# Masks, a bias, two projections and a query spread moved in a two-layer perceiver kernel on one core

## The chip, the cores and the metric

The kernel runs on one core of a Trainium2 chip. The metric is the device time in microseconds of one execution. A core has TensorE (PE, matrix products), VectorE (DVE), ScalarE (ACT), GpSimd (POOL) and the queue engine SyncE (SP). They run on their own and wait for each other by semaphores. The matrix product writes PSUM, of which there are eight banks of 128 x 512 fp32 numbers.

## The reference, cut to what matters

Two batches of 128 rows of width 128 pass six residual steps, each behind a layer norm:

```python
x = x + xattn0(ln(x), ctx)            # softmax(x ctx^T) ctx, ctx: [2, 2048, 128]
x = x + attn0(ln(x), qkv, out)        # 16 heads of 8
x = x + ffn_fp6(ln(x), w, b)          # x and w rounded to a 6-bit grid in blocks of 32
x = x + xattn1(ln(x), ctx, ctx, ...)  # 16 heads; softmax over the QUERIES (axis=1), then @ v
x = x + linear_attn(ln(x), ...)       # relu features, causal cumsum
x = x + moe(ln(x), ...)               # 32 experts, top 8, and a shared one
```

What the change touches:

```python
k = keys @ Wk + bk                      # 2 x 2048 context rows
v = values @ Wv + bv
sm = softmax(einsum('nlhd,nshd->nlhs', q, k) / sqrt(8), axis=1)
attn = einsum('nlhs,nshd->nlhd', sm, v)
# linear attention: for t2 <= t only
q_prime, k_prime = relu(q @ proj), relu(k @ proj)
out[t] = sum_{t2<=t} (q_prime[t].k_prime[t2]) v[t2] / (sum_{t2<=t} q_prime[t].k_prime[t2] + 1e-6)
```

## The kernel before, in words

All six steps are one program, and every engine's order is written out by hand. Wait counts on named semaphores join them.

**Keys and values of the context attention.** The 4096 context rows are eight chunks of 512. `keys(k)` is one fp32 product of 512 columns into bank `K_BANK[k]`. ScalarE copies it out rounded (`k_hi`), TensorE subtracts this part again (`keys_rest`), and ScalarE copies what is left (`k_lo_act`; for chunks 0 and 1 VectorE does it). Chunks 2 to 7 go through this ladder one behind the other, and SyncE stores both parts to memory and loads them back in the layout of the loop. `values(k)` first spreads the bias over the bank with `pick` and `bv_parts` (L1048) and adds four products of 128 columns (L1052); ScalarE copies the bank to `vx`, a part of the tile `big` (`v_copy`, L560). Chunks 3 to 7 of the keys and all values are filled in between the steps of the first attention, of the 6-bit feed-forward step and of the queries. So `keys(3)` stands ahead of the two projections of the first attention (`project_b`, L1227), whose operand `aT` VectorE makes batch by batch (L880). Behind the projections VectorE updates x (L800), takes its variance, normalises and quantises it; TensorE transposes this (L1250), ScalarE copies it (L641), TensorE multiplies (L1257).

**Queries.** For each of four groups g of four heads TensorE makes a product of 256 columns in bank g (L1270). ScalarE writes `ehi`, the part for the odd quarters of the rows (L651), and VectorE `qsel`, sum less `ehi` (L904). Then `qsel` of batch 0 is spread to four heads by a mask column each: `qst[:, 0, g, h, :] = qsel * mask4[h]`. This is done for two groups at once (`hf`), heads 0 and 1 by VectorE (L898), heads 2 and 3 by ScalarE (L657). The first `scores` wait for the spread of their half.

**The loop.** 32 tiles t of 128 context rows, four steps k each. TensorE: `scores(k)` (L1289) into one of six banks, `shift(k)` (L1296), which subtracts the maxima that VectorE made of it (L914), and `apply` (L1308), three tiles later. ScalarE: the exponential, in one instruction for even k (L678), in four with row sums for odd k (L687). GpSimd sums the even ones: `half` (L517), `quart` (L524); VectorE finishes them two tiles later (L919, `z`) and inverts (L932, `rz`). GpSimd multiplies the values with it (`scale_values`, L510, `vs`). The order on GpSimd is `half(t)`, `scale_values(t-1)`, `quart(t)`.

**Linear attention.** Features of head pairs p in bank p (L1359), rectified by ScalarE (p 0, 2, 1, 3; L703) and VectorE (p 4, 6, 5, 7; L969). Then two phases `ph` of pair products (L1370), each into four banks `pair_bank(b, u, ph)`. Each bank is first filled with a large negative number for the future (`forbid_future`, L1363); the rectifying copy then makes a zero of it: ScalarE for u = 0 (L707), VectorE for u = 1 (L974).

## Time and profile before

| | |
|---|---|
| median of 3 runs | 223.82 us (223.39 to 224.0) |
| profiled execution | 223.95 us |
| its span | 222.2 us |
| granted TensorE clock | 1.00 (mean) |
| PE busy | 210.8 us, 95% |
| DVE busy | 168.1 us, 76% |
| ACT busy | 152.6 us, 69% |
| POOL busy | 109.8 us, 49% |

The span is from the first to the last instruction of the profile. An engine's busy time is the time in which one of its instructions was under way. Instructions of one engine overlap at their ends, so the start of the next, and not the duration, tells what one costs in a row. The share of a whole span is an average over parts with different limits.

### The profile page before, as it was taken

To read this page: it belongs to the slowest core of one execution; us is meant where nothing else is said; L and a number is where in the kernel's file an instruction comes from. 1 tells how busy PE (TensorE), PEld (TensorE's weight loads), DVE (VectorE), ACT (ScalarE), POOL (GpSimd) and SP (SyncE) were. 2 spreads that over 40 slices of the span, in tenths; PEclk is the share of its full clock that TensorE was granted. 3 is DMA by queue.
4 is the path that set the end of the run, shared out by engine and by line. 5 is a ranking of instruction groups with operands and counts; after the bars stand their busy time and mean duration, and the time that the engine had idled before them with its cause. 6 is when DMAs were issued, how large, how long until landed. Compare 5 with 4: busy or idle time off the path is not lost.

```text
span 222.2 us, 5247 instructions
## 1 busy us (share of the span) xinstructions
PE 210.8 (95%) x1692; PEld 144.3 (65%) x1692; DVE 168.1 (76%) x389; ACT 152.6 (69%) x684; POOL 109.8 (49%) x168
## 2 busy tenths in 40 slices
PE   7999999999988899999999999999988899999995
PEld 6569962765876455566655565655545478679994
DVE  3385866568558989999999999999985367565664
ACT  2256176538587999999999999999990156343330
POOL 4789138001311687777787777787761430300000
PEclk9999999999999999999999999999999999999999
DMA  5945028907800254496989323330000000000000
GB/s 142 332 110 117 0 73 249 236 17 225 249 3 15 49 137 127 131 215 141 204 170 255 82 76 99 94 96 3 3 3 0 0 3 3 0 0 3 0 0 25
DMA packets 36345, 20.48 MB, mean 92 GB/s; under 512 B 4793, under 2 KB 35166, under 8 KB 36190
## 3 DMA queue, kind: packets, MB, share of 16 engines
q1 hardware_dynamic: 36174, 20.08, 34.6%
q8 instruction: 13, 0.21, 0.4%
q14 instruction: 14, 0.11, 0.2%
q10 hardware_dynamic: 144, 0.07, 0.1%
HBM read 15.55 MB, written 4.33 MB: 89 GB/s over the span
## 4 chain that ended last, share of the span: by engine, by line
PE 42%; POOL 30%; ACT 11%; issue 10%; DVE 3%; DMA 2%; POOLq 1%; SPq 0%; DVEq 0%; ACTq 0%
POOL half L517 16%; POOL quart L524 8%; POOL vs L510 5%; ACT arena L687 4%; PE PS L1432 4%; PE PS L1433 3%; PE PS L1109 3%; PE PS L1074 3%; PE PS L1038 3%; PE PS L1447 3%; PE PS L1208 3%; ACT arena L678 2%; DMA cx<-in_ctx_dram 2%; PE PS L1157 2%; PE PS L1370 2%
## 5 line engine op out<-in xcount | busy, mean ns | idle before, releaser
L914 DVE TENSOR_REDUCE mD<-PS 128x4 fp32r<-128x512 f32 x128 | 82.9, 672 | 4.8 <-PE PS L1289 3.5
L687 ACT ACTIVATE arena<-PS 128x128 f32<-128x128 f32 x256 | 79.1, 474 | 0.0
L687 ACT ACTIVATION_READ_ACCUMULATOR arena<-PS 128x1 f32 x256 | 74.8, 407 | 0.0
L1289 PE MATMUL PS<-qst,kst 128*128 128x512 f32 x128 | 55.2, 434 | 2.4 <-DVE qst L898 1.2
L517 POOL TENSOR_TENSOR half<-arena 128x512 f32<-128x512 f32 x31 | 39.8, 1283 | 27.1 <-ACT arena L678 27.1
L678 ACT ACTIVATE arena<-PS 128x512 f32<-128x512 f32 x64 | 49.9, 779 | 0.0
L1296 PE MATMUL PS<-mD,minus_r 128*128 128x512 f32 x128 | 43.6, 380 | 0.0
L1289 PEld LDWEIGHTS PS<-qst,kst 128*128 128x128 f32 x128 | 23.8, 187 | 25.3 <-ACT arena L687 8.9
L1308 PE MATMUL PS<-arena,vs 128*32 128x256 f32 x512 | 34.3, 385 | 0.8 <-POOL vs L510 0.8
L1296 PEld LDWEIGHTS PS<-mD,minus_r 128*128 128x128 f32 x128 | 24.0, 188 | 3.4 <-DVE mD L914 0.8
L424 POOL TENSOR_TENSOR rstd<-mv,mhalf 128x1 f32<-128x1 f32 x12 | 6.7, 562 | 35.5 <-DVE mv L753 35.5
L1308 PEld LDWEIGHTS PS<-arena,vs 128*32 128x32 f32 x512 | 13.4, 109 | 14.6 <-issue 7.2
L524 POOL TENSOR_TENSOR quart<-half 128x256 f32<-128x256 f32 x31 | 22.6, 730 | 0.1
L727 ACT ACTIVATE arena<-PS,vcol 128x256 f32<-128x256 f32 (+1 forms) x17 | 7.9, 473 | 14.0 <-PE PS L1433 13.9
L510 POOL TENSOR_TENSOR vs<-big,rz 128x128 f32<-128x128 f32 x32 | 13.1, 408 | 4.7 <-DVE rz L932 1.8
L1007 DVE SCALAR_TENSOR_TENSOR arena<-PS,vcol,arena 128x256 f32<-128x256 f32 (+1 forms) x17 | 8.2, 483 | 8.2 <-ACT arena L727 8.2
L919 DVE TENSOR_REDUCE z<-quart 128x8 f32<-128x256 f32 x31 | 12.7, 409 | 0.7 <-POOL quart L524 0.7
L542 ACT COPY xnT<-PS 128x128 f32<-128x128 f32 x10 | 2.4, 270 | 11.0 <-PE PS L1035 10.9
L1432 PE MATMUL PS<-xnT,cxT 128*128 128x256 f32 x32 | 9.8, 387 | 0.0
L1447 PE MATMUL PS<-wd,arena 128*128 128x128 f32 x64 | 9.5, 276 | 0.1
L1433 PE MATMUL PS<-xnT,cxT 128*128 128x256 f32 x32 | 9.5, 379 | 0.0
L484 POOL TENSOR_TENSOR vm<-v,onesm 128x128 f32<-128x128 f32 x16 | 6.7, 460 | 5.0 <-DVE v L861 2.9
(221 smaller groups left out, 350.3 us busy)
## 6 DMA issues: line engine op xcount, KB each, us to landing
kst<-kscr SPq DMA_DIRECT2D x64, 128.0 KB, 2.8
kscr<-khi SPq DMA_DIRECT2D x8, 256.0 KB, 3.1
kscr<-arena SPq DMA_DIRECT2D x8, 256.0 KB, 3.3
cx<-in_ctx_dram SPq DMA_DIRECT2D x4, 256.0 KB, 4.9
cx<-in_ctx_dram SPq DMA_DIRECT2D x1, 1024.0 KB, 7.8
wxq<-in_L_xattn_Wq_dram SPq DMA_DIRECT2D x4, 64.0 KB, 3.5
qst<-qsel SPq DMA_DIRECT2D x16, 16.0 KB
w<-in_L_attn_qkv_w_dram SPq DMA_DIRECT2D x1, 192.0 KB, 3.0
```

What stands on the lines that cost most here:

```text
L510: nc.gpsimd.tensor_tensor(vs[:, t % TSLOTS, :, :].rearrange("p g (h d) -> p (g h) d", h=GH), vx[:, t // NT, t % NT, :].rearrange("p (h d) ...
L517: nc.gpsimd.tensor_tensor(half[:, t % 2, :, :, :], ex[:, t % TSLOTS, 0:G:2, :, 0:T // 2], ex[:, t % TSLOTS, 0:G:2, :, T // 2:T], ALU.add). ...
L524: nc.gpsimd.tensor_tensor(quart[:, t % TSLOTS, :, :, :], half[:, t % 2, :, :, 0:T // 4], half[:, t % 2, :, :, T // 4:T // 2], ALU.add).the ...
L678: nc.scalar.activation(ex[:, t % TSLOTS, k % G, :, :].rearrange("p h t -> p (h t)"), PS[:, k % SBANKS, :], ACT.Exp, scale=SCALE).then_inc( ...
L687: last = nc.scalar.activation(ex[:, t % TSLOTS, k % G, h, :], PS[:, k % SBANKS, T * h:T * h + T], ACT.Exp, scale=SCALE, accum_out=z[:, t % ...
L914: v.tensor_reduce(mD[:, k % MSLOTS, :], PS[:, k % SBANKS, :].rearrange("p (h t) -> p h t", h=GH), AX.X, ALU.max).then_inc(d_max_ready, 1)
L1289: mm(PS[:, k % SBANKS, :], kst[:, t // 2 % KPAIRS, G * (t % 2) + g, :], qst[:, t // NT, g, :, :].rearrange("p h t -> p (h t)"), start=True ...
L1296: mm(PS[:, k % SBANKS, :], minus_r[:, :], mD[:, k % MSLOTS, :, None].broadcast_to([128, GH, T]), start=False, stop=True, skip_group_check= ...
L1308: last = mm(PS[32 * g:32 * g + 32, 6 + t // NT, 2 * T * part:2 * T * part + 2 * T], vs[:, t % TSLOTS, g, :], ex[:, t % TSLOTS, g, 2 * part ...
L1432: mm(PS[0:rows, 2 * (n % 3), 0:B * T], lg_, xf, start=True, stop=True)
L1433: mm(PS[0:rows, 2 * (n % 3), B * T:2 * B * T], lu, xf, start=True, stop=True).then_inc(f_gate_up_ready, 1)
L1447: last = mm(PS[:, 6 + b, 0:D], hh[:, n % 3, T * b:T * b + T] if n else hh[0:I, 0, T * b:T * b + T], wd[:, n - 1, :] if n else wds[:, :], s ...
```

## The change

Five edits in one:

1. `project_b(0)` and `project_b(1)` stand ahead of `keys(3)`.
2. The value bias is no longer made by TensorE (`pick`, `bv_odd`, `bv_parts` go). GpSimd adds it in place to `vx`, one chunk at a time (`bias_values`): chunks 0 to 3 before the loop, 4 to 7 behind `quart` of tiles 3, 6, 9 and 12. `bias_residual(3)` moves to tile 15.
3. The queries are spread one group at a time: heads 0 and 1 by one VectorE multiply with broadcast operands, head 2 by ScalarE, head 3 by GpSimd. The first four `scores` wait for their group alone.
4. In the linear attention the banks of u = 1 get no `forbid_future`. VectorE multiplies them by the 0/1 tile `causal` where it rectified them.
5. The waits are fitted to these.

```diff
+V_BIAS_TILES = [3, 6, 9, 12]
...
-            link(nc.gpsimd.memset(pick[:, :].bitcast(F32), 0.0))
-            link(nc.gpsimd.memset(pick[0:1, :].bitcast(F32), 1.0))
-            link(nc.gpsimd.memset(pick[32:33, :].bitcast(F32), 1.0))
...
+            def bias_values(k):
+                gp.wait_ge(v_rows_ready, k + 1)
+                rows = vx[:, k // 4, 4 * (k % 4):4 * (k % 4) + 4, :]
+                nc.gpsimd.tensor_tensor(rows, rows, rowb[:, RB_XV:RB_XV + 1, :].broadcast_to([128, 4, D]),
+                                        ALU.add).then_inc(v_biased_ready, 1)
+
+            bias_values(0)
             layer_norm(3)
-            gp.wait_ge(xn_ready, 6)
-            bias_residual(3, RB_XO)
+            bias_values(1)
+
+            for g in range(G):
+                gp.wait_ge(d_q_parts_ready, g + 1)
+                nc.gpsimd.tensor_scalar(qst[:, 0, g, 3, :], qsel[:, 0, g, :].bitcast(F32), mask4[:, 3:4], None,
+                                        ALU.mult).then_inc(d_queries_pool_ready, 1)
+
+            for k in (2, 3):
+                bias_values(k)
...
                 if t % 4 == 0:
-                    gp.wait_ge(v_rows_ready, t // 4 + 1)
+                    gp.wait_ge(v_biased_ready, t // 4 + 1)
...
+                if t in V_BIAS_TILES:
+                    bias_values(4 + V_BIAS_TILES.index(t))
+                if t == NT - 1:
+                    bias_residual(3, RB_XO)
...
-            def spread_queries(hf):
-                act.wait_ge(d_q_parts_ready, 2 * hf + 2)
-                for h in (2, 3):
-                    nc.scalar.activation(qst[:, 0, 2 * hf:2 * hf + 2, h, :], qsel[:, 0, 2 * hf:2 * hf + 2, :].bitcast(F32),
-                                         ACT.Copy, scale=mask4[:, h:h + 1]).then_inc(d_queries_act_ready, 1)
+            def spread_queries(g):
+                act.wait_ge(d_q_parts_ready, g + 1)
+                nc.scalar.activation(qst[:, 0, g, 2, :], qsel[:, 0, g, :].bitcast(F32),
+                                     ACT.Copy, scale=mask4[:, 2:3]).then_inc(d_queries_act_ready, 1)
 
             queries_high(0)
             queries_high(1)
+            spread_queries(0)
             queries_high(2)
-            spread_queries(0)
+            spread_queries(1)
             queries_high(3)
+            spread_queries(2)
             v_copy(5)
-            spread_queries(1)
+            spread_queries(3)
...
-            v.tensor_scalar(bv_odd[:, :], rowb[:, RB_XV, :], oddq[:, 0:1], None, ALU.mult).then_inc(bv_odd_ready, 1)
-            dve.wait_ge(bv_odd_ready, 1)
-            v.tensor_tensor(bv_parts[:, :], rowb[:, RB_XV, :], bv_odd[:, :].bitcast(F32), ALU.subtract).then_inc(bv_parts_ready, 1)
...
+            for g in range(G):
+                dve.wait_ge(d_q_high_ready, g + 1)
+                v.scalar_tensor_tensor(qsel[:, :, g, :], PS[:, g, 0:B * T].rearrange("p (b t) -> p b t", b=B),
...
+                dve.wait_ge(d_q_parts_ready, g + 1)
+                v.tensor_tensor(qst[:, 0, g, 0:2, :], qsel[:, 0, g:g + 1, :].bitcast(F32).broadcast_to([128, 2, T]),
+                                mask4[:, 0:2, None].broadcast_to([128, 2, T]), ALU.mult).then_inc(d_queries_dve_ready, 1)
...
-                    v.tensor_scalar(pair_rows(b, 1, ph), PS[:, pair_bank(b, 1, ph), :].rearrange("p (h t) -> p h t", h=4),
-                                    0.0, None, ALU.max).then_inc(e_masked_dve_ready, 1)
+                    v.tensor_tensor(pair_rows(b, 1, ph), PS[:, pair_bank(b, 1, ph), :].rearrange("p (h t) -> p h t", h=4),
+                                    causal[:, None, :].broadcast_to([128, 4, T]), ALU.mult).then_inc(e_masked_dve_ready, 1)
...
             def values(k, halves=(0, 1)):
-                if 0 in halves:
-                    mm(PS[:, V_BANK[k], :], pick[:, :], bv_parts[:, None, :].broadcast_to([128, 4, D]),
-                       start=True, stop=False, skip_group_check=True)
                 for half_ in halves:
                     for j in (2 * half_, 2 * half_ + 1):
...
-                                  start=False, stop=True, skip_group_check=True)
+                                  start=True, stop=True)
...
+            project_b(0)
+            project_b(1)
             keys(3)
-            project_b(0)
             pe.wait_ge(wf_quantised, 1)
             nc.tensor.transpose(PS[:, 7, 0:128], wf[:, :], ident[:, :]).then_inc(wT_psum_ready, 1)
-            project_b(1)
             keys(4)
...
                 if k < G:
-                    pe.wait_ge(d_queries_dve_ready, 2 * (g // 2 + 1))
-                    pe.wait_ge(d_queries_act_ready, 2 * (g // 2 + 1))
+                    pe.wait_ge(d_queries_dve_ready, g + 1)
+                    pe.wait_ge(d_queries_act_ready, g + 1)
+                    pe.wait_ge(d_queries_pool_ready, g + 1)
...
-                                  start=False, stop=True, skip_group_check=True)
+                                  start=(u == 1), stop=True, skip_group_check=True)
...
                 pe.wait_ge(e_feat_act_ready, 2 * ph + 2)
-                forbid_future(0, 1, ph)
                 pe.wait_ge(e_feat_dve_ready, 2 * ph + 2)
-                forbid_future(1, 1, ph)
```

TensorE's order from the first attention's last head products to the values of chunk 0, before (`PS<-wT,aT` is a projection, `PS<-cxT,wxk` a key chunk, `PS<-khi,minus_r` its rest, `PS<-bv_parts,pick` the bias):

```order
L1208 MATMUL PS<-arena,vm 32x128 x16
L1038 MATMUL PS<-cxT,wxk 128x512
L1227 MATMUL PS<-wT,aT 128x128
L1232 MATMUL PS<-ident,wf 128x128
L1227 MATMUL PS<-wT,aT 128x128
L1038 MATMUL PS<-cxT,wxk 128x512
L1043 MATMUL PS<-khi,minus_r 128x512
```

and of the changed kernel:

```order
L1212 MATMUL PS<-arena,vm 32x128 x16
L1231 MATMUL PS<-wT,aT 128x128 x2
L1045 MATMUL PS<-cxT,wxk 128x512
L1237 MATMUL PS<-ident,wf 128x128
L1045 MATMUL PS<-cxT,wxk 128x512
L1050 MATMUL PS<-khi,minus_r 128x512
```

Both projections moved ahead of key chunk 3, and only the transpose of `wf` is left between chunks 3 and 4.

VectorE's order from the layer norm of the queries to the first maxima of the loop, before:

```order
L763 TENSOR_SCALAR xn<-x,mv,rstd 128x128 x2
L895 TENSOR_SCALAR vcol_odd<-vcol,oddq 128x4
L904 SCALAR_TENSOR_TENSOR qsel<-PS,vcol,ehi 128x2x128 x2
L898 TENSOR_SCALAR qst<-qsel,mask 128x2x128 x2
L904 SCALAR_TENSOR_TENSOR qsel<-PS,vcol,ehi 128x2x128 x2
L898 TENSOR_SCALAR qst<-qsel,mask 128x2x128 x2
L914 TENSOR_REDUCE mD<-PS 128x4 x11
```

and of the changed kernel:

```order
L907 TENSOR_SCALAR vcol_odd<-vcol,oddq 128x4
L910 SCALAR_TENSOR_TENSOR qsel<-PS,vcol,ehi 128x2x128
L915 TENSOR_TENSOR qst<-qsel,mask 128x256
L910 SCALAR_TENSOR_TENSOR qsel<-PS,vcol,ehi 128x2x128
L915 TENSOR_TENSOR qst<-qsel,mask 128x256
L910 SCALAR_TENSOR_TENSOR qsel<-PS,vcol,ehi 128x2x128
L915 TENSOR_TENSOR qst<-qsel,mask 128x256
L910 SCALAR_TENSOR_TENSOR qsel<-PS,vcol,ehi 128x2x128
L915 TENSOR_TENSOR qst<-qsel,mask 128x256
L921 TENSOR_REDUCE mD<-PS 128x4 x11
```

There are four instructions of each kind in both, but now they alternate, and one spread holds two heads of one group where it held one head of two groups.

GpSimd's order around tile 3 of the loop, before (`half`, `vs` and `quart` of one tile are three rows):

```order
L517 TENSOR_TENSOR half<-arena 128x512
L510 TENSOR_TENSOR vs<-big,rz 128x128
L524 TENSOR_TENSOR quart<-half 128x256
L517 TENSOR_TENSOR half<-arena 128x512
L510 TENSOR_TENSOR vs<-big,rz 128x128
L524 TENSOR_TENSOR quart<-half 128x256
```

and of the changed kernel:

```order
L527 TENSOR_TENSOR half<-arena 128x512
L520 TENSOR_TENSOR vs<-big,rz 128x128
L534 TENSOR_TENSOR quart<-half 128x256
L499 TENSOR_TENSOR big<-big,rowb 128x512
L527 TENSOR_TENSOR half<-arena 128x512
L520 TENSOR_TENSOR vs<-big,rz 128x128
L534 TENSOR_TENSOR quart<-half 128x256
```

One addition of 128x512 stands between two tiles, at four places of the loop.

## Rows read from the trace of the kernel before

**Rows 1.** Window table: stretch, its length, busy us and instructions by engine, clock, DMA.
```profile
55.00:69.30 14.30, 12.96 (x89) 11.45 (x88) 8.58 (x26) 9.26 (x21) 2.61 (x4) 1.00 0.38 109
...
160.00:172.00 12.00, 10.34 (x109) 5.87 (x109) 8.80 (x23) 6.99 (x43) 5.83 (x9) 1.00 0.01 2
```

**Rows 2.** Costliest groups: what, count | busy us, mean ns | idle before.
```profile
L678 ACT ACTIVATE arena<-PS 128x512 f32<-128x512 f32 x64 | 49.9, 779 | 0.0
```

**Rows 3.** Timeline, TensorE, 47 to 55: start us, us, instruction, count.
```profile
47.31 1.12 PE L1038 MATMUL PS<-cxT,wxk 128*128 128x512 f32 x2
...
53.78 0.48 PE L1048 MATMUL PS<-bv_parts,pick 128*128 128x512 f32 x1
54.09 1.05 PE L1052 MATMUL PS<-wxv,cxT 128*128 128x128 f32 x8
```

**Rows 4.** Timeline, VectorE, 47 to 53; in brackets idle before and releaser.
```profile
47.56 0.29 DVE L880 TENSOR_TENSOR aT<-PS,qt 128x128 f32<-128x128 f32 x1
48.69 0.29 DVE L800 TENSOR_TENSOR x<-PS,xb 128x128 f32<-128x128 f32 x1 [0.84 <-PE PS L1227]
...
52.64 0.42 DVE L777 TENSOR_TENSOR qt<-xn,qrc 128x256 f32<-128x256 f32 x1
```

**Rows 5.** Timeline, ScalarE, 55 to 57.5.
```profile
55.42 0.69 ACT L555 ACTIVATE arena<-PS,vcol 128x512 fp32r<-128x512 f32 x1 [0.57 <-PE PS L1043]
56.01 1.12 ACT L560 COPY big<-PS 128x512 f32<-128x512 f32 x2
57.02 0.38 ACT L641 COPY xnT<-PS 128x256 f32<-128x256 f32 x1
```

**Rows 6.** Timeline, all engines, 61 to 70.
```profile
61.38 0.44 ACT L542 COPY xnT<-PS 128x128 f32<-128x128 f32 x2
...
62.67 1.48 ACT L651 ACTIVATE ehi<-PS,vcol_odd,oddq 128x256 fp32r<-128x256 f32 x3 [0.85 <-PE PS L1270]
63.27 0.94 DVE L904 SCALAR_TENSOR_TENSOR qsel<-PS,vcol,ehi 128x256 fp32r<-128x256 f32 x2 [2.13 <-ACT ehi L651]
...
64.24 0.62 DVE L898 TENSOR_SCALAR qst<-qsel,mask 128x256 fp32r<-128x256 f32 x2
...
66.69 1.88 DVE L914 TENSOR_REDUCE mD<-PS 128x4 fp32r<-128x512 f32 x3
...
67.17 0.47 PE L1289 MATMUL PS<-qst,kst 128*128 128x512 f32 x1 [1.20 <-DVE qst L898]
...
68.52 0.46 PE L1296 MATMUL PS<-mD,minus_r 128*128 128x512 f32 x1
...
69.28 0.60 ACT L678 ACTIVATE arena<-PS 128x512 f32<-128x512 f32 x1
```

**Rows 7.** Timelines, GpSimd and VectorE, one tile of the loop.
```profile
83.65 1.29 POOL L517 TENSOR_TENSOR half<-arena 128x512 f32<-128x512 f32 x1 [0.54 <-ACT arena L678]
85.01 0.41 POOL L510 TENSOR_TENSOR vs<-big,rz 128x128 f32<-128x128 f32 x1
85.37 0.73 POOL L524 TENSOR_TENSOR quart<-half 128x256 f32<-128x256 f32 x1
86.70 1.29 POOL L517 TENSOR_TENSOR half<-arena 128x512 f32<-128x512 f32 x1 [0.59 <-ACT arena L678]
...
86.86 0.41 DVE L919 TENSOR_REDUCE z<-quart 128x8 f32<-128x256 f32 x1
```

**Rows 8.** Timelines, linear attention and the masked heads before it.
```profile
178.12 1.20 PE L1363 MATMUL PS<-future_r,minus_r 128*128 128x512 f32 x4
179.25 2.06 PE L1370 MATMUL PS<-big 64*128 64x128 f32 x32
...
163.94 0.63 DVE L939 TENSOR_TENSOR otmp<-PS,mask 128x512 f32<-128x512 f32 x1
...
177.44 2.48 DVE L969 TENSOR_SCALAR big<-PS 128x512 f32<-128x512 f32 x4 [0.97 <-PE PS L1359]
...
183.60 0.69 DVE L974 TENSOR_SCALAR arena<-PS 128x512 f32<-128x512 f32 x1 [1.53 <-PE PS L1370]
```

More of the change, by code:

```diff
@@ L231, in perceiver @@
         v_rows_ready = sem("v_rows_ready")
-        bv_odd_ready = sem("bv_odd_ready")
-        bv_parts_ready = sem("bv_parts_ready")
+        v_biased_ready = sem("v_biased_ready")
         b_q_psum_ready = sem("b_q_psum_ready")
@@ L262, in perceiver @@
         d_queries_act_ready = sem("d_queries_act_ready")
+        d_queries_pool_ready = sem("d_queries_pool_ready")
         d_queries_spread = sem("d_queries_spread")
@@ L895, in _ @@
             v.tensor_scalar(vcol_odd[:, :], vcol[:, V_XQ:V_XQ + G], oddq[:, 0:1], None, ALU.mult).then_inc(consts_dve_ready, 1)
-            def spread_queries(b, hf, heads):
-                for h in heads:
-                    v.tensor_scalar(qst[:, b, 2 * hf:2 * hf + 2, h, :], qsel[:, b, 2 * hf:2 * hf + 2, :].bitcast(F32),
-                                    mask4[:, h:h + 1], None, ALU.mult).then_inc(d_queries_dve_ready, 1)
-            for hf in range(2):
-                for g in (2 * hf, 2 * hf + 1):
-                    dve.wait_ge(d_q_high_ready, g + 1)
-                    v.scalar_tensor_tensor(qsel[:, :, g, :], PS[:, g, 0:B * T].rearrange("p (b t) -> p b t", b=B),
-                                           vcol[:, V_XQ + g:V_XQ + g + 1],
-                                           ehi[:, g, :].bitcast(F32).rearrange("p (b t) -> p b t", b=B),
-                                           ALU.add, ALU.subtract).then_inc(d_q_parts_ready, 1)
-                dve.wait_ge(d_q_parts_ready, 2 * hf + 2)
-                spread_queries(0, hf, (0, 1))
+            for g in range(G):
+                dve.wait_ge(d_q_high_ready, g + 1)
+                v.scalar_tensor_tensor(qsel[:, :, g, :], PS[:, g, 0:B * T].rearrange("p (b t) -> p b t", b=B),
+                                       vcol[:, V_XQ + g:V_XQ + g + 1],
+                                       ehi[:, g, :].bitcast(F32).rearrange("p (b t) -> p b t", b=B),
+                                       ALU.add, ALU.subtract).then_inc(d_q_parts_ready, 1)
+                dve.wait_ge(d_q_parts_ready, g + 1)
+                v.tensor_tensor(qst[:, 0, g, 0:2, :], qsel[:, 0, g:g + 1, :].bitcast(F32).broadcast_to([128, 2, T]),
+                                mask4[:, 0:2, None].broadcast_to([128, 2, T]), ALU.mult).then_inc(d_queries_dve_ready, 1)
             def maxima(k):
```

4 lines of the change are left out of this document (removed).

## The prediction

> **What bounds the kernel now.** I read the window table first, then the costliest groups, then the timelines of the engines ahead of the context attention, in its loop and in the linear attention. The window table shows TensorE busy nearly everywhere, 12.96 of 14.3 us in 55 to 69.3, at a granted clock of 1.00 [rows 1]. Its share alone says little. The groups say more: ScalarE's exponentials of the loop (64 of one form, with 256 of the other between them) sat idle 0.0 us before them [rows 2]. From the first exponential at 69.28 us [rows 6] to the end of the loop ScalarE is never idle. GpSimd's `half` additions, which wait for ScalarE, start 3.05 us apart (83.65 and 86.70 [rows 7]): that is ScalarE's time for one of the 32 tiles. So the program has three parts with different limits: a stretch before 69.28 where dependencies decide, a loop in which only ScalarE's own work counts and whose end follows its start one to one, and the tail after it, in which the chain of waits runs mostly through TensorE. A change is worth what it does to the start of the first exponential, to ScalarE in the loop, and to the tail.
>
> **1. Projections ahead of the key chunk.** Now TensorE starts chunk 3 of the keys at 47.31 and the projection of batch 0 only behind it [rows 3]; its heads had been ready since before that, and batch 1's are ready at 47.56 + 0.29 = 47.85 [rows 4]. VectorE waits 0.84 us for the projection and updates x at 48.69 [rows 4]. Put first, projection 0 is done when VectorE comes free at 47.85, so x is updated at about 47.9: VectorE's chain (variance, layer norm, quantisation) is 0.8 us earlier. But TensorE now has nothing from some 47.5 to 47.9 and starts chunk 3 at about 48.15 instead of 47.31. The order puts the transpose of `wf` and chunk 4 behind it; before, the two projections stood between as well, some 0.22 us each (four matmuls of this size took 1.05 with their end [rows 3]), so chunk 4 starts not 0.84 but about 0.4 us late. From there TensorE and ScalarE feed each other (high part, rest, low part of each chunk) with no slack, and I take 0.37 us through the ladder. Its last step ahead of the values, ScalarE's low part of chunk 5, let TensorE begin them at 53.78 [rows 3]; now at about 54.1.
>
> **2. Value bias off TensorE.** Eight bias matmuls go, each worth 0.31 us of TensorE (53.78 to 54.09 [rows 3]), 2.5 us in sum. The first one pays for the ladder's delay: the values of chunk 0 stood behind it until 54.09; now they start at 54.1 without it. So ScalarE's low part of chunk 7 (55.42), its two value copies (56.01) and the transposed x behind them (57.02 [rows 5]) stay where they were, within 0.1. The 0.8 us that VectorE gained waits there in ScalarE's queue: the transpose is ready some 0.2 us earlier and the copy is not. Edit 1 therefore earns nothing (bounds: 0.3 lost if it costs more than edit 2 gives back, 0.3 gained if ScalarE catches up).
> After 57 us the missing matmuls thin TensorE out. At the layer norm for the queries it transposes batch 0 at once, so ScalarE's two copies of the normalised x (0.44 us in one go from 61.38 [rows 6]) are no longer one behind the other: 0.15 to 0.2 us gained. VectorE loses two small operations where it waited anyway.
>
> **3. Queries spread group by group.** Now: high part of group 0 on ScalarE at 62.67; VectorE's `qsel` 0 and 1 at 63.27 (0.94 for both); the spreads 0.62 for two groups; then the same for groups 2 and 3; so the third scores matmul starts at 67.17, behind it the last value chunk, and the first shift only at 68.52, and the exponential at 69.28 [rows 6]. The maximum it needs was done at about 67.35 (three in 1.88 from 66.69): the shift stood 1.2 us in TensorE's queue, behind the values that waited for the third scores.
> New: with 0.2 us from part 2, `qsel` 0 ends at 63.55. VectorE then alternates a `qsel` (0.48) and a two-head multiply. The latter is a tensor_tensor of 128x256; its nearest row is the quantisation's multiply of the same size, with a broadcast operand too, 0.42 [rows 4]; the spreads that it replaces took 0.31 each [rows 6] and bound it below. I take 0.42. Four pairs of 0.90 and small gaps from 63.07: group 2 is spread at 65.85, group 3 at 66.75. ScalarE does one head of 128 columns per group (0.3) and keeps up. GpSimd does one head; no such operation of it is in the trace, the nearest is its 128x128 `vs` at 0.41 [rows 7], and up to 0.9 each it keeps pace, since the groups come 0.9 apart. So the third scores matmul starts at 65.95 instead of 67.17, the last values run 66.2 to 67.2, and the copy of them on ScalarE is over at 67.8. What is late next is VectorE: it begins its maxima at 66.75 (now 66.69), the first ends at 67.4, the shift runs 67.45 to 67.95, the first exponential starts at 68.0. That is 1.3 us earlier. Bounds: 1.6 if the multiplies cost as little as the old spreads, 0.7 if GpSimd takes 0.9 and the copies on ScalarE get in the way. The next shifts follow VectorE at 0.63 each against ScalarE's 0.76 per step, so ScalarE isn't starved again (maxima: three in 1.88 [rows 6]; steps: four in 3.05 [rows 7]).
>
> **4. Bias additions in GpSimd's loop.** Each is an in-place 128x512 tensor_tensor, the form of `half`, 1.29 us [rows 7]. Two come before the queries (at about 56.7 and 60.6, in GpSimd's waits), two after them, from 66.8 to 69.4; the first `half` comes no sooner than 70.2. Four stand in the loop, behind `quart` of tiles 3, 6, 9 and 12. GpSimd is idle 0.59 us before a `half`. So `half` of the next tile is 0.7 us late, and its `quart` 0.6, since `vs` now finds its reciprocal ready. The `quart` shown ended 85.37 + 0.73 = 86.10 and VectorE's `z` reduction of that tile began at 86.86: 0.76 us of room [rows 7]. The next tile is back in step. `bias_residual(3)` at tile 15 is half as large and delays by less. I take nothing. If 0.1 did spill over, VectorE's lead over ScalarE (the six score banks) hides it. SP's queue is passed by none of this.
>
> **5. Masks of the linear attention.** Of four masking matmuls a phase two go. Phase 0 starts them at 178.12 and the pairs at 179.25, 1.13 us, 0.28 each; phase 1 repeats the same 1.13 [rows 8]. They are on the chain. In phase 1 TensorE waits for nothing: 0.55 gained. In phase 0 the pairs still need VectorE's second feature copy, done at about 178.7 (four in 2.48 from 177.44), so they start near 178.8: 0.45. VectorE's masked copy becomes a multiply from PSUM. Its form is there, `otmp`, 0.63, against 0.69 for the copy that it replaces [rows 8]: no cost. Sum 1.0, bounds 0.7 and 1.1.
>
> **The sum** on the profiled execution, 223.95 us (span 222.2, 1.75 around it): 1.3 + 1.0 = 2.3, so 221.65. The median of the runs is 223.82, 0.13 lower, which gives 221.5. I say 221.6.
>
> **Rivals.**
> A. *VectorE and GpSimd get in each other's way in the spread.* They multiply the same `qsel` at the same time, which the kernel now never does. If each of VectorE's four multiplies waits out one of GpSimd's (0.41), VectorE's maxima start 1.6 us later and the gain before the loop is gone: only part 5 is left, 222.9. Against it: in the loop VectorE's `z` reduction from SBUF keeps its 0.41 (86.86) beside a `half` (86.70) [rows 7].
> The Trainium skill, GPSIMD Engine Reference, section Specifications, says that GpSimd's SBUF interfaces are shared with VectorE and contended when VectorE has two SBUF inputs; the new multiply has two, the old spread had one. No row here shows that pair at once. By that rule the sum would be rival A's, or part of it.
> B. *The loop gets a new bound, slower.* If a bias addition took twice the `half` row, 2.56, GpSimd would be 2.0 us late at `quart`, VectorE 1.25 past its room, four times: 5.0 us lost, 226.7. It decides from 1.86 us for one addition (0.55 exposed each, four times 0.55 being the 2.2 gained). For it: GpSimd has only 0.55 to 0.6 us a tile. Against it: shape, types and engine are `half`'s, and VectorE's lead would hide a part.
> C. *Edit 1 hurts.* The ladder delay isn't paid by edit 2, and everything to the loop is 0.4 late: 222.0.
> D. *The first part isn't bound as I read it*: the last value copies on ScalarE, or the keys from memory, hold the first exponential, and half of 1.3 arrives: 222.3.
> A slower TensorE clock I leave out of the sum: at 10.34 us busy of 12 the clock stayed 1.00 [rows 1], and the thinned stretch will be at about 10.6 of 13.
>
> **Chances.** Forecast 0.70, A 0.11, B 0.04, C 0.07, D 0.08. The forecast's own bounds are 1.4 to 2.7 us gained, 221.1 to 222.4. With C and D inside and A at the edge the range is 221.0 to 222.8, which leaves out B, most of A and the tails. This kernel's measurement tells 0.3% (0.67 us) from nothing. Faster than 223.15: forecast, C, D and most of A, 0.90. Same 0.06. Slower 0.04, B.
>
> **What would show it.** The first exponential near 68.0; the third scores matmul near 66.0 and VectorE's maxima starting where they did; x updated at 47.9 but ScalarE's copy of the transposed x still at 57.0; ScalarE idle 0.0 in the loop with 3.04 us a tile; VectorE waiting under 0.2 us for `quart` of tiles 4, 7, 10, 13; about 0.57 us from the first masking matmul to the pairs in phase 1. Wrong would be: an exponential group with idle time (B), multiplies on VectorE over 0.6 or a GpSimd spread over 0.9 (A), the transposed x copied later than 57.3 (C), a loop that starts at 68.0 and doesn't end 1.3 earlier.

## The result, and the profile after

| | before | after |
|---|---|---|
| median, timed side by side (14 runs each) | 223.43 us (223.03 to 224.05) | 222.87 us (222.44 to 223.44) |
| profiled execution, its span | 223.95, 222.2 us | 222.44, 220.6 us |
| mean granted TensorE clock | 1.00 | 1.00 |
| busy PE, DVE, ACT, POOL | 210.8, 168.1, 152.6, 109.8 us | 208.9, 168.7, 152.1, 121.9 us |

The ratio after to before is 0.9969, with the interval 0.9958 to 0.998. The change is worth about 0.7 us, where the forecast was 2.3 and its own bounds were 1.4 to 2.7. The time of 222.87 lies just outside the range of 221.0 to 222.8. The direction was right. The profiled execution of after is an early one: its first scores of the first attention began at 7.46 us against 7.98 before, where TensorE had waited 0.71 us for a transfer of the context. The change isn't needed for such a difference: masks, a run below that has only one of its edits, far behind this place, is nearly as early. So absolute starts mislead by 0.5 us. I count from the *anchor* instead, the second batch's last products of the heads of the first attention (L1212 here, L1208 before, of the form 32 products `arena,vm`). They stand right ahead of the first place that the change moves. The anchor was at 46.32 before, and is at 45.80 in after. In the other runs it lies between 45.90 (masks) and 46.82 (order).

Three rows of before that are needed here: the anchor, VectorE's normalisation of the second batch for the queries, and the products of the normaliser of the linear attention (start us, us, instruction; in brackets the idle time before it and what ended it):

```profile
46.32 1.06 PE L1208 MATMUL PS<-arena,vm 128*32 128x128 f32 x32
60.66 0.35 DVE L763 TENSOR_SCALAR xn<-x,mv,rstd 128x128 f32<-128x128 f32 x1 [0.44 <-POOL rstd L424]
184.44 1.98 PE L1208 MATMUL PS<-arena,onesm 128*32 128x128 f32 x64
```

The timeline of TensorE after, from the anchor to the first shift and then in the linear attention, in the same form:

```profile
45.80 1.06 PE L1212 MATMUL PS<-arena,vm 128*32 128x128 f32 x32
46.79 1.09 PE L1231 MATMUL PS<-wT,aT 128*128 128x128 f32 x4
...
66.09 0.47 PE L1293 MATMUL PS<-qst,kst 128*128 128x512 f32 x1 [0.35 <-POOL qst L508]
66.94 0.48 PE L1293 MATMUL PS<-qst,kst 128*128 128x512 f32 x1 [0.39 <-POOL qst L508]
67.25 1.05 PE L1056 MATMUL PS<-wxv,cxT 128*128 128x128 f32 x8
68.07 0.46 PE L1300 MATMUL PS<-mD,minus_r 128*128 128x512 f32 x1
...
177.44 0.73 PE L1367 MATMUL PS<-future_r,minus_r 128*128 128x512 f32 x2
178.20 2.06 PE L1374 MATMUL PS<-big 64*128 64x128 f32 x32
180.19 0.73 PE L1367 MATMUL PS<-future_r,minus_r 128*128 128x512 f32 x2
180.85 2.06 PE L1374 MATMUL PS<-big 64*128 64x128 f32 x32
182.93 1.98 PE L1212 MATMUL PS<-arena,onesm 128*32 128x128 f32 x64
```

The timelines of VectorE, ScalarE and GpSimd after, one row at 47 us and the rest between 56 and 69 us:

```profile
47.32 0.29 DVE L815 TENSOR_TENSOR x<-PS,xb 128x128 f32<-128x128 f32 x1
...
60.15 1.28 DVE L778 TENSOR_SCALAR xn<-x,mv,rstd 128x128 f32<-128x128 f32 x1 [0.44 <-POOL rstd L422]
64.09 0.42 DVE L915 TENSOR_TENSOR qst<-qsel,mask 128x256 fp32r<-128x256 f32 x1
66.99 5.48 DVE L921 TENSOR_REDUCE mD<-PS 128x4 fp32r<-128x512 f32 x9
...
56.51 0.39 ACT L655 COPY xnT<-PS 128x256 f32<-128x256 f32 x1
68.35 0.59 ACT L574 COPY big<-PS 128x512 f32<-128x512 f32 x1 [0.82 <-PE PS L1056]
68.83 0.60 ACT L693 ACTIVATE arena<-PS 128x512 f32<-128x512 f32 x1
...
60.09 1.26 POOL L499 TENSOR_TENSOR big<-big,rowb 128x512 f32<-128x512 f32 x1
64.15 3.39 POOL L508 TENSOR_SCALAR qst<-qsel,mask 128x128 fp32r<-128x128 f32 x4 [2.80 <-DVE qsel L910]
```

Two rows of the costliest groups after, ScalarE's exponentials of the even steps and GpSimd's bias additions (busy us, mean ns | idle before them):

```profile
L693 ACT ACTIVATE arena<-PS 128x512 f32<-128x512 f32 x64 | 49.4, 771 | 0.0
...
L499 POOL TENSOR_TENSOR big<-big,rowb 128x512 f32<-128x512 f32 x8 | 10.2, 1279 | 0.6 <-ACT big L574 0.6
```

Three readings follow.

1. **Nothing was gained ahead of the loop.** The first exponential stands 68.83 - 45.80 = 23.03 us behind the anchor. Before it was 69.28 [rows 6] less 46.32 = 22.96. The forecast had 1.3 us less.
2. **The loop isn't longer**, and ScalarE is idle 0.0 us before the exponentials. From the first exponential to the first masking matmul of the linear attention it is 177.44 - 68.83 = 108.61 us, for 178.12 - 69.28 = 108.84 before [rows 6, 8].
3. **The linear attention is shorter.** From the first masking matmul to the products of the normaliser (`arena,onesm`, x64 above) it takes 182.93 - 177.44 = 5.49 us. Before, these began at 184.44, which is 6.32 us behind 178.12 [rows 8]. That is 0.83 us, and about all of the 0.7 us that the timed runs show.

The suspicion stands in the timeline of VectorE after. Its second normalisation of the query layer norm took 1.28 us, for 0.35 before. The same instruction for the other batch took 0.34 in after. It ended with the bias addition beside it on GpSimd (60.15 + 1.28 = 61.43, 60.09 + 1.26 = 61.35). The second suspect is GpSimd's multiply in the spread, 0.84 us each (four in 3.39), with the second and third scores waiting 0.35 and 0.39 us for it.

### The profile page after: what moved, and what is told of

Its sections match the earlier page's. It is cut to its first block, busy times and chain, and to the rows that moved or that the text cites. A ratio compares the mean times of both kernels' runs of the same rounds, so it can differ in the third digit from the quotient of the medians.

```text
span 220.6 us, 5233 instructions
## 1 busy us (share of the span) xinstructions
PE 208.9 (95%) x1680; PEld 142.6 (65%) x1680; DVE 168.7 (76%) x387; ACT 152.1 (69%) x684; POOL 121.9 (55%) x177
## 4 chain that ended last, share of the span: by engine, by line
PE 44%; POOL 32%; issue 11%; ACT 8%; DVE 4%; POOLq 0%; DVEq 0%; ACTq 0%
POOL half L527 15%; POOL quart L534 9%; POOL vs L520 5%; PE PS L1434 4%; PE PS L1065 3%; PE PS L1435 3%; PE PS L1113 3%; PE PS L1078 3%; PE PS L1449 3%; PE PS L1045 3%; ACT arena L702 2%; PE PS L1212 2%; PE PS L1374 2%; PE PS L1161 2%; PE PS L1073 2%
## 5 line engine op out<-in xcount | busy, mean ns | idle before, releaser
L693 ACT ACTIVATE arena<-PS 128x512 f32<-128x512 f32 x64 | 49.4, 771 | 0.0
L499 POOL TENSOR_TENSOR big<-big,rowb 128x512 f32<-128x512 f32 x8 | 10.2, 1279 | 0.6 <-ACT big L574 0.6
```

The lines of the kernel that those rows point to most:

```text
L693: nc.scalar.activation(ex[:, t % TSLOTS, k % G, :, :].rearrange("p h t -> p (h t)"), PS[:, k % SBANKS, :], ACT.Exp, scale=SCALE).then_inc( ...
```

## The experiments

The table gives, for all kernels on which the argument rests, the distance from the anchor to ScalarE's copy of the transposed x and to the first exponential, and the ratio to before where it was timed. Quiet and turned, with one execution each, have a section of their own.

| kernel | transposed x | first exponential | ratio (interval) |
|---|---|---|---|
| before | 10.70 | 22.96 | 1 |
| after | 10.71 | 23.03 | 0.9969 (0.9958 to 0.998) |
| masks | 10.70 | 22.96 | 0.9963 (0.9949 to 0.9977) |
| projection | 11.08 | 23.33 | 1.0022 (1.001 to 1.0034) |
| order | 10.44 | 22.73 | 0.9957 (0.9941 to 0.9973) |
| wait | 10.71 | 22.08 | 0.9933 (0.9919 to 0.9947) |
| three | 10.71 | 23.06 | 0.997 (0.9957 to 0.9984) |
| form | 10.71 | 23.08 | 0.9971 (0.9958 to 0.9984) |
| early | 10.70 | 21.59 | 0.9902 (0.9886 to 0.9918) |
| early_order | 10.45 | 21.32 | 0.9906 (0.9889 to 0.9924) |
| beside | 10.69 | 23.58 | one execution |
| beside1 | 10.70 | 23.16 | one execution |

### Wait: the bias addition behind the normalisation

```diff
             layer_norm(3)
+            gp.wait_ge(xn_ready, 6)
             bias_values(1)
```

> The changed kernel with one wait more: GpSimd begins the bias addition of chunk 1 only when VectorE has normalised both batches of x for the queries. Theory 1 (the addition, running from 60.09, keeps VectorE from its normalise of batch 1, which took 1.28 us there for 0.35 before the change): that normalise is back at 0.35, the queries and the first exponential come 0.9 us earlier, and the time falls by 0.9 us against the changed kernel, to about 1.6 us under the kernel before (ratio 0.993). Rival 1 (the long normalise is an artefact of the profile, or what it delays is hidden behind the value products): the time stays within 0.2 us of the changed kernel, ratio 0.997. Rival 2 (GpSimd's queue, the addition only moved, is now late for the spread of the queries): less than 0.4 us gained, and the first scores wait longer for GpSimd.

VectorE, GpSimd and TensorE in the timeline of this kernel, and ScalarE's last copy of the values and first exponential:

```profile
60.51 0.34 DVE L779 TENSOR_SCALAR xn<-x,mv,rstd 128x128 f32<-128x128 f32 x1 [0.44 <-POOL rstd L422]
60.94 1.27 POOL L499 TENSOR_TENSOR big<-big,rowb 128x512 f32<-128x512 f32 x1 [0.46 <-DVE xn L779]
66.37 0.47 PE L1294 MATMUL PS<-qst,kst 128*128 128x512 f32 x1 [0.39 <-POOL qst L509]
67.48 0.46 PE L1301 MATMUL PS<-mD,minus_r 128*128 128x512 f32 x1
67.76 0.59 ACT L575 COPY big<-PS 128x512 f32<-128x512 f32 x1 [0.81 <-PE PS L1057]
68.24 0.60 ACT L694 ACTIVATE arena<-PS 128x512 f32<-128x512 f32 x1
```

The normalisation is back at 0.34 us, the addition is as long as ever and merely later, and the first exponential comes 23.03 - 22.08 = 0.95 us sooner. The time follows: the ratio falls by 0.0036, 0.8 us. One moved start of one GpSimd instruction gives back 0.95 of the 1.37 us that were missing ahead of the loop.

### Beside and beside1: the same hold, made in the kernel before

The kernel before has no bias additions. Each of these two puts one GpSimd operation of 128x512 on an unused tile (filled once at the start of the program) behind the root of the layer norm, one with two inputs and one with one.

```diff
             layer_norm(3)
+            nc.gpsimd.tensor_tensor(otmp[:, :, :], otmp[:, :, :], otmp[:, :, :], ALU.add)        # beside
+            nc.gpsimd.tensor_scalar(otmp[:, :, :], otmp[:, :, :], 2.0, None, ALU.mult)           # beside1
```

> The kernel before with one GpSimd instruction more, on a tile that nothing reads by then: an in-place addition of 128x512 with both inputs in SBUF, right behind the two reciprocal roots of the queries' layer norm, where the changed kernel has its bias addition. Nothing else of the change is in it. Theory 1 (VectorE's normalise, from SBUF to SBUF with one tensor input, cannot run beside a GpSimd instruction and waits for its end): the normalise of batch 1 takes about 1.28 us for 0.35, and what follows comes 0.9 us later than in the kernel before. Rival (the stretch needs something else of the change, such as the earlier values or the copy that GpSimd waits for): it stays at 0.35.

> As the last, but GpSimd's instruction has one input, a multiply of 128x512 by 2 in place. Theory 1 in its wide form (any GpSimd instruction of that kind holds VectorE's normalise until its end): the normalise of batch 1 takes as long as GpSimd's instruction runs beside it. Narrow form (only a GpSimd instruction with two inputs does): the normalise stays at 0.35. The run also gives GpSimd's time for one input and 512 columns; by its 0.84 us for 128 columns in the spread I expect over 1.5 us.

VectorE and GpSimd, first in beside:

```profile
60.30 1.05 DVE L765 TENSOR_SCALAR xn<-x,mv,rstd 128x128 f32<-128x128 f32 x1 [0.44 <-POOL rstd L424]
60.24 1.04 POOL L502 TENSOR_TENSOR otmp<-otmp 128x512 f32<-128x512 f32 x1
```

and in beside1:

```profile
60.94 0.63 DVE L765 TENSOR_SCALAR xn<-x,mv,rstd 128x128 f32<-128x128 f32 x1 [0.44 <-POOL rstd L424]
60.88 1.50 POOL L502 TENSOR_SCALAR otmp<-otmp 128x512 f32<-128x512 f32 x1
```

Beside shows the hold without anything else of the change: where the GpSimd instruction is 1.04 us long, the normalisation is 1.05, so it waits to the other's end, as it did beside 1.26 us in after. The sizes expected, 1.28 and 0.9 us later behind it, were those of the longer addition: the first exponential is 23.58 - 22.96 = 0.62 us late, in one execution. Beside1 missed in both forms of the theory: next to a one-input instruction of 1.50 us the normalisation took 0.63, neither 0.35 nor until 62.38. It is delayed by 0.28 and not held to the end, and the first exponential is 0.20 late.

### Form: is it VectorE's form that is held?

In after, the second normalisation is written with the root as a broadcast tensor, so with two inputs from SBUF instead of one.

```diff
-                    normalise(k, b).then_inc(xn_ready, 1)
+                    if k == 3 and b == 1:
+                        dve.wait_ge(ln_rstd_ready, B * k + b + 1)
+                        v.scalar_tensor_tensor(xn[:, b, :], x[:, b, :], mv[:, b, 0:1], rstd[:, b, 0:1].broadcast_to([T, D]),
+                                               ALU.subtract, ALU.mult).then_inc(xn_ready, 1)
+                    else:
+                        normalise(k, b).then_inc(xn_ready, 1)
```

> The changed kernel, in which VectorE's normalise of batch 1 for the queries is written with two tensor inputs (x less the mean, times the reciprocal root broadcast along the row), the same numbers; GpSimd's bias addition stays beside it. Theory A (only VectorE instructions with one SBUF tensor input wait for GpSimd; those with two go on, as the multiplies of the queries did at 0.42 beside GpSimd's): it takes 0.30 to 0.40, and the time falls by 0.8 us as in the run with the wait, ratio 0.9935. VectorE's small instruction behind it, 128x4 with one input, then waits instead, up to 1 us, but ScalarE needs it only 1.5 us later. Theory B (two SBUF inputs meet GpSimd in the same way): it takes 1.2 us or more and the time stays, ratio 0.997.

```profile
60.48 1.34 DVE L784 SCALAR_TENSOR_TENSOR xn<-x,mv,rstd 128x128 f32<-128x128 f32 x1 [0.44 <-POOL rstd L422]
60.42 1.26 POOL L499 TENSOR_TENSOR big<-big,rowb 128x512 f32<-128x512 f32 x1
```

Both forms of VectorE are held by a two-input GpSimd instruction, and the time is after's. It doesn't help to rewrite VectorE's side.

### Three: the spread without GpSimd

VectorE multiplies three heads (128x384), ScalarE takes the fourth. The diff is cut to the multiply.

```diff
-                nc.gpsimd.tensor_scalar(qst[:, 0, g, 3, :], ..., mask4[:, 3:4], None, ALU.mult)
-                v.tensor_tensor(qst[:, 0, g, 0:2, :], ... [128, 2, T], mask4[:, 0:2, None] ..., ALU.mult)
+                v.tensor_tensor(qst[:, 0, g, 0:3, :], ... [128, 3, T], mask4[:, 0:3, None] ..., ALU.mult)
```

> The changed kernel with head 2 as well in VectorE's multiply (three heads, 128x384), head 3 on ScalarE, none on GpSimd. Theory 2 (each of the first scores waits for GpSimd's multiply, 0.84 us for 0.42 on VectorE, and this makes the first shift 0.4 us late): VectorE's multiply takes about 0.55, the third scores matmul comes 0.1 to 0.3 us earlier than now, and VectorE's maxima 0.5 us later than now, so that they become what is waited for: 0.0 to 0.3 us gained, ratio 0.996. Rival (GpSimd's and VectorE's multiplies share a port and both are stretched by it): VectorE's multiply falls below 0.5 in spite of its third head, and 0.5 us or more is gained. The normalise of batch 1 stays at 1.28 in both.

VectorE, GpSimd and TensorE:

```profile
60.37 1.27 DVE L772 TENSOR_SCALAR xn<-x,mv,rstd 128x128 f32<-128x128 f32 x1 [0.44 <-POOL rstd L421]
61.57 1.25 DVE L901 TENSOR_SCALAR vcol_odd<-vcol,oddq 128x4 f32<-128x4 f32 x1
67.74 3.67 DVE L915 TENSOR_REDUCE mD<-PS 128x4 fp32r<-128x512 f32 x6
60.31 3.71 POOL L498 TENSOR_TENSOR big<-big,rowb 128x512 f32<-128x512 f32 x3
68.48 0.48 PE L1293 MATMUL PS<-mD,minus_r 128*128 128x512 f32 x1 [0.20 <-DVE mD L915]
```

No gain. The wait for GpSimd became a wait for VectorE, whose multiply is 0.56 and whose maxima start late, 0.20 us of it visible at the shift. The rows hold a second lesson. With GpSimd's spreads gone, three additions run in one go from 60.31, and now a VectorE instruction on a column of four (`vcol_odd`, 0.22 us in after) takes 1.25 us as well, up to the end of the second addition.

### Early: the last values behind the first scores

With the wait of the first experiment, the values of the last chunk go behind the first scores instead of the third, so they no longer stand in TensorE's queue behind the third group's spread.

```diff
-            for k in range(AHEAD):
-                scores(k)
+            scores(0)
             values(7)
+            for k in range(1, AHEAD):
+                scores(k)
```

> The kernel of the run with the wait, and the last chunk of the values on TensorE right behind the first scores instead of behind the third, in the time in which TensorE waits for GpSimd's spread. Theory 2 (with the normalise mended, the first shift waits for nothing but its place behind these values, which stand behind the third scores and so behind GpSimd's third multiply): the shift starts when VectorE's first maximum is done, the first exponential comes 0.5 to 0.6 us earlier than with the wait alone (21.5 us behind the start of the first attention's last head products, for 22.1), ratio to before 0.9905 to 0.991. Rival (ScalarE's copies of the values or the second and third scores become late in turn): 0.2 us or less, ratio 0.9925.

TensorE and ScalarE:

```profile
64.73 0.48 PE L1294 MATMUL PS<-qst,kst 128*128 128x512 f32 x1
65.05 1.05 PE L1057 MATMUL PS<-wxv,cxT 128*128 128x128 f32 x8
66.57 0.47 PE L1294 MATMUL PS<-qst,kst 128*128 128x512 f32 x1 [0.23 <-DVE qst L916]
67.20 0.48 PE L1301 MATMUL PS<-mD,minus_r 128*128 128x512 f32 x1 [0.17 <-DVE mD L922]
67.80 0.60 ACT L694 ACTIVATE arena<-PS 128x512 f32<-128x512 f32 x1 [0.32 <-PE PS L1301]
```

The first exponential comes another 22.08 - 21.59 = 0.49 us earlier, and the ratio falls by 0.0031 more, 0.7 us (0.49 is well inside the intervals). Two things make up the 0.49. The shift starts 0.33 us earlier from the anchor, since it no longer stands behind the values, and now waits for VectorE, which is the state that the prediction had expected of the change itself. And the exponential starts 67.80 - 67.20 = 0.60 us behind the start of the shift, where it was 68.24 - 67.48 = 0.76 in wait: there ScalarE's copy of the last values, begun at 67.76, still stood before it. The same 0.76 is found before (69.28 - 68.52 [rows 6]) and in after (68.83 - 68.07), with the same copy in front. Its median is 221.7 us (221.31 to 222.22) beside 223.86 for before on the same chip: this version beats both kernels.

### Quiet and turned: how long is GpSimd's multiply?

Both start from early. Quiet repeats GpSimd's spread form where VectorE only waits, and adds a one-input multiply of 128x256 ahead of the loop. Turned puts two tiny copies ahead of VectorE's multiply, so that GpSimd's starts first.

```diff
+                nc.gpsimd.tensor_scalar(otmp[:, g, :].bitcast(F32R), rowb[:, RB_XV, :], mask4[:, 3:4], None, ALU.mult)  # quiet, twice
+                v.tensor_copy(pad[:, 0, g:g + 1], vcol[:, g:g + 1])                                                     # turned, two of them
```

> The version that waits and takes the scores early, with three more operations on GpSimd whose output nothing reads: twice its own spread form (128x128, mask column, fp32r out) after the bias addition of chunk 1, where VectorE only waits, and a one-input 128x256 multiply by 2 before the loop, where VectorE reduces from PSUM. Theory L (the two engines take turns at a shared access; GpSimd's four multiplies at the spread began 0.06 us after VectorE's of 0.42 and took 0.84 because they stood behind it): the form takes 0.40 to 0.48 us each where VectorE is idle, as GpSimd's 128x128 product in the loop (0.41), and still 0.84 in the spread. Theory O (0.84 is the operation's own time, its column operand or its output type): 0.80 to 0.86 in both places. The 128x256 multiply: by L 0.45 to 0.8, by O about 0.75 to 0.85, half of the 1.50 of the 128x512 one; it alone separates little. The time is not used.

> The same version with two copies of one column put on VectorE between each qsel and its two-head multiply, so that GpSimd's multiply of the same qsel starts first. Theory L (who starts first keeps the access to the end): GpSimd's spread falls from 0.84 to 0.40 to 0.50 us, and VectorE's multiply rises from 0.42 to over 0.6, up to 0.85. Theory O (own times): GpSimd stays at 0.84, VectorE's multiply at 0.42, only starting 0.1 to 0.2 later. The time is not used.

GpSimd in quiet:

```profile
62.23 1.19 POOL L507 TENSOR_SCALAR otmp<-rowb,mask 128x128 fp32r<-128x128 f32 x2
63.61 3.40 POOL L511 TENSOR_SCALAR qst<-qsel,mask 128x128 fp32r<-128x128 f32 x4 [0.18 <-DVE qsel L914]
```

and GpSimd and VectorE in turned:

```profile
63.40 3.80 POOL L510 TENSOR_SCALAR qst<-qsel,mask 128x128 fp32r<-128x128 f32 x4 [1.37 <-DVE qsel L912]
63.47 0.41 DVE L919 TENSOR_TENSOR qst<-qsel,mask 128x256 fp32r<-128x256 f32 x1
```

In quiet both theories missed: away from the multiplies of the others the form takes 0.60 us (its two, 0.600 and 0.613, the second in part beside a `qsel` of VectorE), beside them 0.84. So 0.60 is near its own time, and 0.24 comes with the place, if not with the tiles, which differ. The 128x256 multiply took 0.85, as theory O had it. In turned theory L missed: started first, GpSimd took 0.88 and not 0.40 to 0.50, and didn't hold VectorE's multiply, which stayed at 0.41. So the two don't take turns.

### Masks, projection, order: the parts alone

Masks is before with edit 4 alone, the prediction's part 5. Projection is before with both projections ahead of chunk 3 and nothing else; its edit is shown. Order is after with the projections put back, and early_order is early with the same.

```diff
+            project_b(0)
+            project_b(1)
             keys(3)
-            project_b(0)
...
-            project_b(1)
             keys(4)
```

> The kernel before with the mask edit alone: the banks of u = 1 in the linear attention get no masking matmul and VectorE multiplies by the causal tile. Theory (the two profiles of before and after, read in this stretch): from the first masking matmul to the normaliser's products 5.49 us for 6.32, so 0.83 us gained, ratio 0.9963. If so, all that the change earns in sum (0.7 us) is this edit, and the other three together earn nothing. Rival (the linear attention gains 1.0 as forecast and the rest of the change loses 0.3): ratio 0.9955. Rival (this edit is worth less than 0.5, and the change earned the rest ahead of the loop): ratio above 0.998.

> The kernel before with one edit of the change alone, both projections ahead of key chunk 3; the bias matmuls of the values stay. Theory 3 (the late chunk 3 delays the ladder by 0.35 to 0.4 us, which the missing bias matmul paid for in the changed kernel and here nothing does): x is updated 0.8 us earlier, but ScalarE's copy of the transposed x comes 0.3 to 0.4 us later than in the kernel before (11.0 to 11.1 us behind the start of the first attention's last head products, for 10.70), the time rises by that, ratio 1.001 to 1.002. Rival (the ladder catches up, and the edit is neutral or earns): ratio 0.999 or less.

> The changed kernel with the projections back in their old places, keys of chunk 3 first. Theory 3 (what VectorE gains by the early projections waits in ScalarE's queue, and the late chunk 3 costs the ladder what the missing bias matmul gives back): without the delay the low part of chunk 7 and the value copies come about 0.35 us earlier, the quantised x is ready 0.5 us later than ScalarE could take it before, and ScalarE's copy of the transposed x comes 0.1 to 0.3 us earlier than in the changed kernel; the time falls by that, ratio to before 0.9955 to 0.9965. Rival (the early projections do help): the time rises by 0.3 us or more against the changed kernel, ratio 0.9985. The normalise of batch 1 stays at 1.28 unless GpSimd's addition and it no longer meet.

> The best kernel so far (the changed one with the wait and with the last values behind the first scores) and the projections back behind key chunk 3. Theory 3: ScalarE's copy of the transposed x comes 0.3 us earlier, as in the run that had only this undone (10.44 us behind the start of the last head products for 10.71), and all behind it; the first exponential at 21.3 for 21.59; 0.2 to 0.3 us gained, ratio to before 0.989. Rival (with the rest mended something else ends there, and it makes no difference): 0.990 as without it.

TensorE in masks, in the linear attention:

```profile
177.71 0.73 PE L1363 MATMUL PS<-future_r,minus_r 128*128 128x512 f32 x2
...
183.19 1.98 PE L1208 MATMUL PS<-arena,onesm 128*32 128x128 f32 x64
```

VectorE and ScalarE in projection:

```profile
48.05 0.29 DVE L800 TENSOR_TENSOR x<-PS,xb 128x128 f32<-128x128 f32 x1
57.62 0.38 ACT L641 COPY xnT<-PS 128x256 f32<-128x256 f32 x1
69.87 0.60 ACT L678 ACTIVATE arena<-PS 128x512 f32<-128x512 f32 x1
```

Masks takes 183.19 - 177.71 = 5.48 us where after takes 5.49, and its ratio of 0.9963 is that of after, within the intervals: the prediction's other four parts together gave nothing that these can tell. Projection is the counterproof for the first. Batch 0's x is updated 48.05 - 46.54 = 1.51 us behind the anchor, against 48.69 [rows 4] less 46.32 = 2.37 before, so VectorE is 0.86 us earlier. Yet everything behind ScalarE's queue is 0.37 to 0.38 late, and the program is slower by 0.2%. In after the bias matmuls that are gone pay it back (10.71 against 10.70). With the projections put back, order and early_order bring the transposed x 0.25 to 0.27 us forward, and the first exponential by 0.30 and 0.27. In the ratios that is inside the intervals both times, so whether part 1 is worth undoing stays unsettled.

## Why the prediction was wrong, by its own steps

**Part 4, the step that failed.** The prediction placed two bias additions "before the queries (at about 56.7 and 60.6, in GpSimd's waits)" and took nothing for them. It looked at whether GpSimd was free, and not at who ran beside it. The second addition began 0.06 us ahead of the VectorE instruction on which the queries hang and held it to its own end: 1.28 us for 0.35, 0.93 on the path. That they would meet could be read beforehand: the prediction has the addition at 60.6, and the normalisation of before stands at 60.66. It is no chance either. GpSimd's root of the variance releases the normalisation, and the addition stands right behind the root in GpSimd's queue, so it starts first (60.09 for 60.15, and in the same order in beside, beside1, form, three and order). Wait shows the price by taking it away (0.95 us at the first exponential, 0.8 in the time), beside by making it elsewhere. The loop was read rightly. Two rows of after, in tile 4, the first behind an addition:

```profile
85.44 0.73 POOL L534 TENSOR_TENSOR quart<-half 128x256 f32<-128x256 f32 x1
...
86.38 0.41 DVE L926 TENSOR_REDUCE z<-quart 128x8 f32<-128x256 f32 x1
```

`quart` was done at 86.17, and the `z` reduction began at 86.38 without having waited for it. So 0.2 us of the 0.76 of room is left, and as much at tiles 7, 10 and 13. An addition takes 1.28 us, far from rival B's double of a `half` (which is 2.58, where the prediction has 2.56).

**Rival A had the mechanism and the wrong place.** It feared the two engines at the spread, at 222.9. There, neither after nor turned shows VectorE held: its multiply is 0.42 and 0.41. It happened four microseconds sooner, at the layer norm, with an addition that the prediction had filed under free time. Its argument against itself, the `z` reduction that keeps 0.41 beside a `half` [rows 7], is true of that reduction and doesn't carry over to another operation.
The Trainium skill, SBUF — State Buffer, section SBUF: two separate sides, calls the access that VectorE and GpSimd share an exclusive lock which the first one holds for its whole instruction, for a VectorE operation in its two-port mode or, against a GpSimd one that reads SBUF, with two SBUF inputs. For the normalisation beside the additions the traces agree, in either form (1.28 and 1.34 us), though which port mode the one-input form runs in, no trace here shows. For the same normalisation beside GpSimd's one-input multiply they don't: it took 0.63 us beside 1.50, and wasn't blocked for the whole instruction. For a two-input multiply beside GpSimd's one-input multiply, turned shows no such thing: 0.41 us, started second. The measurement decides.

**Part 3, mis-sized.** The prediction's third scores were to start at 65.95 and the shift at 67.45. It took "up to 0.9 each" of GpSimd as harmless because the groups come 0.9 apart. The pace was kept, at 0.84 each. But the end of each one counts, not the pace: the second and third scores waited 0.35 and 0.39 us for it, and the values and the shift stood behind. In wait, without the hold, the third scores start 66.37 - 46.16 = 20.21 us behind the anchor, where the forecast's 65.95 is 19.63. "What is late next is VectorE" was false for the change. The last values were late next, on two engines: the shift stood behind them on TensorE, and the first exponential behind ScalarE's copy of them, which the prediction had over at 67.8, ahead of the exponential. Early shows it: with the values out of that place the shift waits for VectorE and 0.49 us come back, 0.33 of them on TensorE and 0.16 on ScalarE. Against the forecast of 21.68 (68.0 less 46.32), wait's 22.08 is 0.40 late. VectorE's multiply itself was 0.42 as taken, and its maxima began a little sooner than forecast, 20.26 us behind the anchor in wait for 20.43. Rival D had named these copies as what could hold the first exponential, and in that it was in part right.

**Parts 1 and 2 came out nearly**: x is updated early (47.32 - 45.80 = 1.52 us behind the anchor, for 2.37 before), the transposed x not at all (10.71 for 10.70), and the bias matmul pays for the delay. Rival C's price of 0.4 is real, 0.37 in projection, where nothing pays. Of the 0.15 to 0.2 us of part 2 ahead of the queries 0.12 show in wait, where the first `qsel` starts 16.83 us behind the anchor for 16.95 before.

**Part 5, right in kind and 0.17 too high.** 0.83 us for 1.0. The pairs began 0.76 and 0.66 us behind the first masking matmul of their phase, where 0.68 and 0.57 were taken. Two matmuls fewer saved 1.13 - 0.66 = 0.47 us and not twice 0.28: what passes between the first of them and the pairs isn't in proportion to their number. VectorE's masked multiply cost 0.69, as much as the copy that it replaced.

**The sum.** Forecast 1.3 + 1.0. Measured ahead of the loop: 1.37 with both of the things mended that stood in the way (early, 22.96 - 21.59), less 0.49 for the place of the last values, less 0.95 for the hold, so 0 within 0.1; then 0.83 in the tail. The terms ahead of the loop are differences of the table's column and add up by construction; that the times fell with them (0.8 and 0.7 us) is what bears them out. That 1.37 is so near the forecast 1.3 is in part luck, since early has the values in another place than the change that was forecast. The profiled execution gives no more. Its 1.6 us of shorter span holds 0.52 from the start of the program and some 0.2 from the loop, which masks, wait and early don't show (108.84 to 108.86 us from the first exponential to the first masking matmul, as before).

**What stays open.** Why a one-input instruction of GpSimd delays the normalisation by 0.28 us and doesn't hold it (beside1). Where 0.24 of the 0.84 in the spread come from. Whether the 0.27 us of the projections' place show in the time.

## What to carry to other kernels

An instruction put into an engine's idle time is free only if nothing on the path runs beside it that it can hold: name the neighbour on the other engine, and let a long GpSimd tensor_tensor start behind a VectorE operation on SBUF, not just ahead of it. The worst place is right behind the GpSimd instruction that releases that VectorE operation. Where several engines share a step, each one's *end* is a start of the next, so that keeping pace isn't enough; and where a wait is shortened, ask what stands in the next queue between the two. Count distances from a shared point ahead of the change, since two profiled executions can differ by more than the change is worth.

## What the runs showed of the hardware

- A GpSimd tensor_tensor of 128x512 (1.04 to 1.28 us) held to its own end each VectorE tensor_scalar or scalar_tensor_tensor from SBUF that met it, even one of four columns (0.22 us became 1.25, in three). Not held were the `z` reductions (0.41) and, in after, the reciprocal of 128x16 (0.24 at 84.22, inside a `half` from 83.83).
- On GpSimd one input isn't cheaper than two: 128x512 times a constant took 1.50 us (beside the normalisation), the addition of two inputs 1.04 (one tile twice) to 1.28 (a broadcast row). A 128x128 multiply by a mask column took 0.60 alone, where the 128x128 tensor_tensor of the loop takes 0.41, and a 128x256 multiply by a constant 0.85, where `quart` takes 0.73 [rows 7].
